# Filling the score stack by two sets of eight heads, adding the output bias on GpSimd, and moving the placing steps

## What was changed

The stack of a sequence is filled by two sets of six copies, for eight heads each: heads with even numbers first, those with odd numbers second, since these are every second partition of the parts. Each set has a semaphore, and TensorE waits for the second set at the third group. The copies of four of the six products need only the first two parts and are issued in slot 1 (first set) and slot 3 (second set); the other two follow in slot 2 and in slot 0 of the next step. In each slot the copy of row maxima is issued before them. The order of heads in the stack, and so in the values and the normalisation, follows. In layers 1 and 2 GpSimd adds the output bias to `f_all` ahead of the attention, in the last slot of the step before, and VectorE adds the projection's result to it in one instruction where it had two. Three of the steps that place a token (`dve_place` 3, 4, 5) stand one slot or some instructions earlier.

```diff
--- before.py
+++ after.py
@@ -116,7 +116,7 @@
         prob1 = sb("prob1", [P, 2, HG, P])
         prob0 = sb("prob0", [P, 2, HG, T])
         oT = sb("oT", [P, 2, NG, T])
-        rden = sb("rden", [P, 2, H])
+        rden = sb("rden", [P, 2, 2, H // 2])
         on = sb("on", [P, 2, 2, P])
         onT = sb("onT", [P, 2, T])
         att = sb("att", [P, 2, 2, P])
@@ -187,7 +187,7 @@
         xT_ps, xT_sb, qk_ps, v_ps = sem("xT_ps"), sem("xT_sb"), sem("qk_ps"), sem("v_ps")
         qkf_sb, split, v_sb = sem("qkf_sb"), sem("split"), sem("v_sb")
         fold_ps, fold_sb, bo_ok = sem("fold_ps"), sem("fold_sb"), sem("bo_ok")
-        stack_dma = [sem("stack_dma0"), sem("stack_dma1")]
+        stack_dma = [[sem(f"stack_dma{par}{half}") for half in range(2)] for par in range(2)]
         row_dma = [sem("row_dma0"), sem("row_dma1")]
         max_ps, max_done, negmax = sem("max_ps"), sem("max_done"), sem("negmax")
         maxT_ps, mT_sb = sem("maxT_ps"), sem("mT_sb")
@@ -199,6 +199,7 @@
         h_ps, gelu_done, y_ps, acc = sem("h_ps"), sem("gelu_done"), sem("y_ps"), sem("acc")
         w1_got, b1_got, w2_got = sem("w1_got"), sem("b1_got"), sem("w2_got")
         top, placed, rank_ps, hk_sb = sem("top"), sem("placed"), sem("rank_ps"), sem("hk_sb")
+        biased = sem("biased")
         x_sent = [sem("x_sent0"), sem("x_sent1")]
         table, pad_dma, zeros_dma = sem("table"), sem("pad_dma"), sem("zeros_dma")
         x_got = [sem("x_got0"), sem("x_got1"), sem("x_got2"), sem("x_got3")]
@@ -290,6 +291,11 @@
 
             return 8 * STACK_DMAS * (i.v + (2 if i.par == 0 else 1))
 
+        def head(position):
+
+            half, n = divmod(position, H // 2)
+            return 2 * n + half
+
         def rows_ready(i, g):
             return 32 * i.v + 16 * (g // 2 + 1)
 
@@ -297,8 +303,8 @@
         def pe_max(i, g, u):
 
             p0 = HG * g
-            if g == 0 and u == 0:
-                pe.wait_ge(stack_dma[i.par], stack_ready(i))
+            if g % 2 == 0 and u == 0:
+                pe.wait_ge(stack_dma[i.par][g // 2], stack_ready(i))
             need(pe, max_done, unit(i, g, u) - 2)
             bk = max_bank[(g + u) % 2]
             q, k = stack[0:SHIFT, i.par, :, 0], stack[0:SHIFT, i.par, :, 1]
@@ -346,7 +352,7 @@
             for kb in range(2):
                 for h in range(HG):
                     o = pv_bank[32 * h:32 * h + 32, kb * P:T]
-                    w = vaug[:, i.par, kb, HG * g + h]
+                    w = vaug[:, i.par, kb, head(HG * g + h)]
                     m = nc.tensor.matmul(o, w, (prob0, prob1)[kb][:, g % 2, h], start=kb == 0, stop=kb == 1,
                                          skip_group_check=True)
             m.then_inc(pv_ps, 1)
@@ -520,7 +526,8 @@
             if t == 0:
                 act.wait_ge(qk_ps, i.v + 1)
                 need(act, split, NSPLIT * (i.v - 1) + 1)
-                need(act, stack_dma[i.par], stack_ready(i) - 16 * STACK_DMAS)
+                for half in range(2):
+                    need(act, stack_dma[i.par][half], stack_ready(i) - 16 * STACK_DMAS)
             for o in (qkf[:, t], parts[:, i.par, t, 0]):
                 nc.scalar.activation(o, pre_bank[:, t * T:(t + 1) * T], ACT.Identity,
                                      bias=bqk_s[:, i.phase, t:t + 1]).then_inc(qkf_sb, 1)
@@ -629,12 +636,12 @@
         def dve_norm(i, qb):
 
             dve.wait_ge(o1_ps, 2 * i.v + qb + 1)
-            o = post_bank[:].rearrange("p (h c) -> p h c", c=32)
+            o = post_bank[:].rearrange("p (s n c) -> p s n c", s=2, c=32)
             need(dve, o2_ps, i.v - 1)
-            nc.vector.reciprocal(rden[:, qb], o[:, :, HD]).then_inc(attn_n, 1)
+            nc.vector.reciprocal(rden[:, qb], o[:, :, :, HD]).then_inc(attn_n, 1)
             dve.wait_ge(attn_n, 4 * i.v + 2 * qb + 1)
-            nc.vector.tensor_tensor(on[:, i.par, qb].rearrange("p (h d) -> p h d", d=HD), o[:, :, 0:HD],
-                                    rden[:, qb].unsqueeze(2).to_broadcast([P, H, HD]),
+            nc.vector.tensor_tensor(on[:, i.par, qb].rearrange("p (n s d) -> p s n d", s=2, d=HD), o[:, :, :, 0:HD],
+                                    rden[:, qb].unsqueeze(3).to_broadcast([P, 2, H // 2, HD]),
                                     ALU.mult).then_inc(attn_n, 1)
 
         def dve_stats(src, st, s, base):
@@ -665,14 +672,15 @@
 
         def dve_residual(i):
 
-            base = NRES * i.v
             dve.wait_ge(o3_ps, i.v + 1)
+            if i.phase > 0:
+                dve.wait_ge(biased, i.v - B + 1)
+                nc.vector.tensor_tensor(pair(f_all, i), post_bank[:, 0:T].rearrange("p (j d) -> p j d", j=2),
+                                        pair(f_all, i), ALU.add).then_inc(res, 2)
+                return
             nc.vector.tensor_tensor(att[:, i.par], post_bank[:, 0:T].rearrange("p (j d) -> p j d", j=2),
                                     bo_s[:, i.phase:i.phase + 1].to_broadcast([P, 2, P]),
                                     ALU.add).then_inc(res, 1)
-            if i.phase > 0:
-                dve.wait_ge(res, base + 1)
-                nc.vector.tensor_tensor(pair(f_all, i), pair(f_all, i), att[:, i.par], ALU.add).then_inc(res, 1)
 
         def summed(i):
 
@@ -841,7 +849,7 @@
             if k == 3 and old:
                 dve_norm(old, 0)
             if k == 3 and placing:
-                dve_place(first, 3)
+                dve_place(first, 5)
             if cur:
                 dve_reduce(cur, k, 1)
             if k == 0 and nxt2 and nxt2.phase == 2:
@@ -855,6 +863,8 @@
             if k == 2 and nxt2:
                 need(dve, pre_rstd, 2 * (nxt2.v - 2) + 2)
                 dve_moments(pre_st, pre_mv[:, nxt2.par], pre_stats, NPRE * nxt2.v)
+            if k == 2 and placing:
+                dve_place(first, 3)
             if k == 2 and ranked:
                 dve_logits(oldest)
             if k == 3 and older and older.phase == 0:
@@ -870,14 +880,12 @@
                 dve_combine(nxt2, 1)
             if k == 2 and older:
                 dve_normalise(older)
+            if k == 2 and placing:
+                dve_place(first, 4)
             if k == 2 and ranked:
                 dve_top(oldest, 0)
             if k == 3 and ranked:
                 dve_top(oldest, 2)
-            if k == 3 and placing:
-                dve_place(first, 4)
-            if k == 3 and placing:
-                dve_place(first, 5)
             if k == 3 and older and older.phase == 0:
                 need(dve, post_rstd, NRSTD * (older.v - 2) + 4)
                 dve_moments(st2, mv2[:, older.par], res, NRES * older.v + 8)
@@ -943,6 +951,13 @@
                 y_got[:, i.par, t, rank], None, y_routed,
                 bass.IndirectOffsetOnAxis(ap=y_at[:, i.par, t, rank:rank + 1], axis=0))\
                 .then_inc(y_fetch[i.par], 16)
+
+        def pool_bias(i):
+
+            pool.wait_ge(xn_ok, 2 * i.v + 2)
+            alone(pool)
+            nc.gpsimd.tensor_tensor(pair(f_all, i), pair(f_all, i),
+                                    bo_s[:, i.phase:i.phase + 1].to_broadcast([P, 2, P]), ALU.add).then_inc(biased, 1)
 
         def pool_slot(step, k):
             nxt, nxt2, older, oldest, first = (item(step, d) for d in (1, 2, -2, -3, -4))
@@ -966,6 +981,8 @@
                 pool_part(nxt)
             if ie:
                 pool_select(ie, ge, 1)
+            if k == 3 and nxt and nxt.phase > 0:
+                pool_bias(nxt)
             nxt3 = item(step, 3) if step_phase(step) == 2 else None
             if nxt3:
                 pool_fetch(nxt3, k)
@@ -979,29 +996,30 @@
                 nc.gpsimd.tensor_copy(hk[:, oldest.par], hn[:, oldest.par]).then_inc(hk_sb, 1)
 
 
+        EARLY_TERMS, LATE_TERMS = (0, 1, 3, 4), (2, 5)
+
         def term_rows(t):
 
             first = t % SPREAD + (t // SPREAD) * SPREAD * HD
             return slice(first, first + SPREAD * (HD - 1) + 1, SPREAD)
 
-        def sp_stack(i, terms):
-
-
+        def sp_stack(i, half, terms):
+
+            if half == 0:
+                sp.wait_ge(split, NSPLIT * i.v + (NSPLIT - 1 if 0 in terms else NSPLIT))
             if 0 in terms:
-                sp.wait_ge(split, NSPLIT * i.v + NSPLIT)
-                need(sp, sT_ps, 12 * (i.v - 2) + 12)
-                alone(sp)
-            qk = parts[:, i.par].rearrange("p w a t -> p (w a) t")
+                need(sp, sT_ps, 12 * (i.v - 2) + 6 * half + 6)
+            alone(sp)
+            heads = slice(half * H // 2, (half + 1) * H // 2)
+            qk = parts[half:P:2, i.par].rearrange("p w a t -> p (w a) t")
             for t in terms:
                 a, b = TERM[t]
-                sp.dma_start(stack[term_rows(t), i.par].rearrange("p h w t -> p (h w) t"),
-                             qk[:, a:b + 4:b + 3 - a]).then_inc(stack_dma[i.par], 16)
+                sp.dma_start(stack[term_rows(t), i.par, heads].rearrange("p h w t -> p (h w) t"),
```

(13 more changed lines are left out.)

## The program it belongs to

```python
x = x + layernorm(attn_plain(layernorm(x)))               # layer 0, w_qkv, w_out, b_out
f = layernorm(x)
for l in range(2):                                        # layers 1 and 2
    f = f + attn(ln(f, ln1), wq[l], wk[l], wv[l], wo[l], biases[l])
    h = ln(f, ln2)
    f = f + (token_moe, seq_moe)[l](h, gate, e_w1, e_b1, e_w2, e_b2)
x = x + layernorm(f)
# attn: softmax(causal(q k^T / sqrt(8))) v, concatenated over 16 heads, @ wo + bo
# moe:  top 2 of 8 gates, softmax of the two, sum of weight * (gelu(h w1 + b1) w2 + b2)
```

## Where the time went without the edit

| | value |
|---|---|
| median of 3 runs | 1254.77 us (1253.03 to 1257.86) |
| the profiled execution, its own time | 1253.16 us |
| its span in the profile | 1251.4 us |
| granted TensorE clock, mean | 0.954 |
| TensorE (PE) busy | 1060.6 us, 85% |
| VectorE (DVE) busy | 980.6 us, 78% |
| ScalarE (ACT) busy | 792.0 us, 63% |
| GpSimd (POOL) busy | 685.8 us, 55% |
| busy in slices of the span (DMA) | 20 to 50% in the first, then mostly 10 to 20% |

### Its profile

The page is one execution under the profiler, slowest core; times in us unless marked ns, Lnnn a source line. Parts: engine busy times, 40 slices in busy tenths (PEclk is TensorE's granted clock), DMA queues, the critical chain, the costliest instruction groups (busy, mean ns, idle before and its releaser), DMA issues. The chain is left out here.

```text
span 1251.4 us, 37899 instructions
## 1 busy us (share of the span) xinstructions
PE 1060.6 (85%) x10453; PEld 789.4 (63%) x10453; DVE 980.6 (78%) x2919; ACT 792.0 (63%) x1908; POOL 685.8 (55%) x1018
## 2 busy tenths in 40 slices
PE   1788999999999999999369997388889889989997
PEld 0565666666666666666269997255656556658986
DVE  3678999999998898899547765368888998876665
ACT  1566777777777767776158886256666666754554
POOL 3345555556656777776723333566676676532332
PEclk9999999999999999999679999589999899989999
DMA  5232111111111221121122222243311212100000
GB/s 144 86 110 78 50 38 42 51 52 53 53 40 45 68 66 52 55 66 43 36 72 67 69 67 74 57 116 99 85 53 53 64 39 67 53 2 10 23 18 21
DMA packets 118053, 73.07 MB, mean 58 GB/s; under 512 B 8384, under 2 KB 112960, under 8 KB 117952
## 3 DMA queue, kind: packets, MB, share of 16 engines
q1 hardware_dynamic: 99296, 53.11, 15.3%
q10 hardware_dynamic: 14560, 10.35, 3.0%
q0 software_dynamic: 4096, 8.40, 2.1%
HBM read 21.68 MB, written 11.60 MB: 27 GB/s over the span
## 5 line engine op out<-in xcount | busy, mean ns | idle before, releaser
L617 DVE TENSOR_REDUCE negm<-bank 128x2 f32<-128x512 f32 (+1 forms) x576 | 389.3, 679 | 82.0 <-PE bank L309 57.0
L505 ACT ACTIVATE prob<-bank 128x512 f32<-128x512 f32 x576 | 339.6, 595 | 127.1 <-PE bank L331 88.8
L898 POOL TENSOR_SCALAR_AFFINE_SELECT prob<-prob 128x512 f32<-128x512 f32 x384 | 248.6, 649 | 172.6 <-ACT prob L505 170.7
L350 PE MATMUL bank<-prob,vaug 128*32 128x256 f32 (+1 forms) x3072 | 168.6, 338 | 4.1 <-ACT oT L511 3.3
L1217 POOL COPY w_job<-w_s 128x512 f32 x104 | 69.1, 665 | 153.4 <-PE bank L1186 152.6
L317 PE MATMUL bank<-stack 126*128 126x256 bf16 x768 | 151.8, 279 | 0.0
L336 PE MATMUL bank<-stack 128*128 128x256 bf16 x768 | 150.8, 278 | 0.9 <-ACT prob L505 0.9
L1208 ACT ACTIVATE prob<-bank,b_job 128x128 f32<-128x128 f32 (+1 forms) x416 | 131.8, 400 | 17.2 <-PE bank L1186 9.9
L1197 PE MATMUL bank<-w_job,prob 128*128 128x128 f32 x1088 | 139.0, 276 | 2.5 <-issue 1.6
L1197 PEld LDWEIGHTS bank<-w_job,prob 128*128 128x128 f32 x1088 | 131.3, 192 | 6.4 <-issue 5.3
L350 PEld LDWEIGHTS bank<-prob,vaug 128*32 128x32 f32 x3072 | 81.5, 110 | 80.7 <-issue 48.9
(11 more groups left out here) (181 smaller groups left out, 2122.0 us busy)
## 6 DMA issues: line engine op xcount, KB each, us to landing
stack<-parts SPq DMA_DIRECT2D x288, 128.0 KB
w_s<-e_w ACTq DMA_DIRECT2D x32, 256.0 KB, 3.0
oT<-x_routed SPq DMA_DIRECT2D x72, 64.0 KB, 1.7
y_routed<-oT SPq DMA_DIRECT2D x36, 128.0 KB, 1.9
stack<-mT SPq DMA_DIRECT2D x192, 4.0 KB
out<-x_all SPq DMA_DIRECT2D x16, 128.0 KB, 1.8
b_all<-e_b ACTq DMA_DIRECT2D x2, 512.0 KB, 8.4
x_routed<-hk,x_at POOLq DMA_INDIRECT x64
```

The costliest lines, as they stand in the source:

```text
L350: m = nc.tensor.matmul(o, w, (prob0, prob1)[kb][:, g % 2, h], start=kb == 0, stop=kb == 1, skip_group_check=True)
L505: nc.scalar.activation(o, s, ACT.Exp, scale=SCALE).then_inc(exp_done, 1)
L617: nc.vector.tensor_reduce(o, s, AX.X, ALU.max, negate=True).then_inc(max_done, 1)
L898: nc.gpsimd.affine_select(out=t, in_=t, compare_op=ALU.is_ge, fill=0.0, base=0, pattern=[[0, HG], [1, P]], channel_multiplier=-1).then_inc ...
```

## Timing with the edit

The edit saved 2.6% of the run time.

| | before | after |
|---|---|---|
| median | 1256.32 us (4 runs) | 1223.42 us (4 runs) |
| lowest to highest | 1253.03 to 1258.11 | 1220.54 to 1225.62 |
| span of the profiled execution | 1251.4 us | 1223.5 us |
| granted TensorE clock, mean | 0.954 | 0.956 |

The kernel is faster: the ratio is 0.974, with a 95% interval of 0.9709 to 0.9771, or 32.9 us between the medians. The kernel before was run again beside each group of experiments, with medians of 1256.51, 1253.70 and 1254.82 us; ratios are against those runs, and one that is given with its interval can differ a little from the quotient of the medians.

A forecast was written before the change was run, and what follows sets the result against it. It took TensorE and VectorE as both close to full, VectorE the likelier limit in the third layer. Gains of 16 + 4 + 4 less 5 made 19 us less, 1236 us, range 1216 to 1254.

The forecast's parts named there:

- one gain: TensorE's 18.5 us of waits for the stack's copies: first eight heads' copies, sent after two parts, return about 4 us.
- The second large term: VectorE's second residual addition (L675) removed: 16 us over 16 third-layer steps, 4 us from 0.25 per second-layer step.
- two costs together: SyncE queue's copies doubled (288 to 576) with rows queued behind, and GpSimd bias beside VectorE's fourth-slot normalisation: 5 us back.
- The strongest way to end slower: Doubled SyncE copies delay rows 0.4 us in 48 steps, hiding VectorE's saving: about 1270 us; slower by over 0.5%: 0.11.
- The placing steps: Moving them shifts small work in 16 steps; the prediction gave it nothing.

## Afterwards

### Why the prediction was right in its total and wrong in its terms

The forecast was 1236 us with a range of 1216 to 1254; 1223.4 was measured. The direction was right and the time lies in the range, but that the sum came near is luck: one gain was put at 4 us and measured 24.7, the other was put at 20 and measured about 6. The whole gain, 32.9 us, is well over the 19 that were forecast.

The main cause of the gain is the filling of the stack (the parts of q and k from which TensorE makes the scores) by two sets of half copies, each behind its slot's row of maxima (the 4 KB copy of negated row maxima of one group of four heads): by themselves, with the residual and the placing steps as before, they took the kernel from 1256.5 to 1231.8 us. This term is the step that failed, by its size. The prediction took 4 of the 18.5 us that TensorE waited for the stack as what the copies for the first eight heads would give back, with no reason for leaving out the other 14.5, and it booked the waits for the rows of maxima, 14.7 us, as a cost that would grow. With the two sets alone the waits for the stack were 4.0 us and those for the rows 8.6. They fell by 14.5 and 6.1 us, together 20.6, and 20.6 us lie between the spans of the two traces (1251.4 and 1230.8). These are not the same microseconds one for one, since all waits of TensorE fell by 14.4 us only (177.5 to 163.1), as others grew. Of the 7.3 us gained from sequence 0 to 5 these two waits make 5.6, from sequence 21 to 31 they fell by 4.6 and the stretch by 3.9, and from 32 to 34 they make only 0.5 of 3.8.

Before, all six copies were issued in the third of four slots, after the third part, and the last had to land before the first slot of the next step. From SyncE's queue in the kernel before, in a step of layer 0 shortly after the last of the expert loads was issued, with TensorE's matmul that waited:

```profile
114.28 1.35 SPq L997 DMA_DIRECT2D stack<-parts  x2
115.99 0.66 SPq L1010 DMA_DIRECT2D stack<-mT  x1
116.70 3.06 SPq L997 DMA_DIRECT2D stack<-parts  x4
```
```profile
123.30 0.39 PE L307 MATMUL bank<-maskneg,identb 128*128 128x512 bf16 x1 [1.06 <-DMA stack<-parts]
```

The last copy was issued at 119.76 and TensorE went on at 123.30. The queue after shows copies of both sets spread over the four slots, with a row ahead of each group:

```profile
149.20 0.66 SPq L1028 DMA_DIRECT2D stack<-mT  x1
149.97 1.31 SPq L1017 DMA_DIRECT2D stack<-parts  x2
153.47 0.66 SPq L1028 DMA_DIRECT2D stack<-mT  x1
154.56 2.63 SPq L1017 DMA_DIRECT2D stack<-parts  x4
157.45 0.66 SPq L1028 DMA_DIRECT2D stack<-mT  x1
158.34 1.30 SPq L1017 DMA_DIRECT2D stack<-parts  x2
```

Three things changed at once here, and no one of them is enough. With the order alone, six whole copies behind the row of the third slot, the kernel took 1344.5 us: the copies went out later, and TensorE waited 98.5 us for the stack. With four of the whole copies a slot earlier as well, all behind the rows, it took 1260.6: the waits for the stack were 7.6 us, but those for the rows 36.4. With half copies in two sets it took 1231.8, with waits of 4.0 and 8.6 us. And with the half copies of the whole change ahead of the rows it took 1451.2. Early whole copies ahead of the rows were not tried.

What the smaller copies add can be read from one and the same place of two kernels. First the whole copies, issued early and behind the rows, then the half copies, both with the matmul that takes up the row:

```profile
461.21 2.67 SPq L998 DMA_DIRECT2D stack<-parts  x4
464.21 0.66 SPq L1009 DMA_DIRECT2D stack<-mT  x1
467.49 0.40 PE L331 MATMUL bank<-stack 128*128 128x128 bf16 x4 [1.12 <-DMA stack<-mT]
```
```profile
446.21 2.72 SPq L1006 DMA_DIRECT2D stack<-parts  x4
449.26 0.65 SPq L1017 DMA_DIRECT2D stack<-mT  x1
451.20 0.39 PE L336 MATMUL bank<-stack 128*128 128x128 bf16 x4
```

Both rows were ready 0.5 to 0.6 us before their issue, and the four copies ahead took 2.7 us to issue in both. Behind four whole copies TensorE had to wait, and went on 3.28 us after the row was issued; behind four half copies it went on after 1.94 us, without a wait. So the row is held up on its way and not at its issue, which points to the bytes of the larger copies ahead of it. What comes on top from TensorE's waiting for only the first eight heads, and from the second eight going out over two more slots, was not separated. Nor was it at the start, where the stack's copies share the DMA engines with the loads of expert weights: in a single run with these loads moved away, and the stack filled as before, sequences 0 to 5 took 85.0 us in place of 90.1, the whole kernel 1254.0.

The second large term, 20 us for VectorE's shorter residual (16 in layer 2, 4 in layer 1), was too large by a factor of three or more. The instruction went as read: an addition with 1247 ns on average disappeared, and the one that stayed takes 414 ns. But with the residual and its bias changed alone nothing was gained (1263.1 us beside 1256.5). TensorE's waits for what VectorE makes of the maxima fell from 54.9 to 27.5 us, and its waits for the rows rose from 14.7 to 45.0; in SyncE's queue two whole copies stood ahead of the row of the third slot, which in the step that was looked into went out 1.5 us after it was ready. On top of the two sets the residual is worth 6.3 us (1231.8 to 1225.5; 4.6 against the kernel before as it ran beside each), and in the traces all of it lies in layer 2. There the same exchange took a part: the waits for the maxima fell from 53.9 to 35.3 us and those for the rows rose from 8.6 to 16.9. VectorE itself did not keep all that it was given either. Of its groups in the kernel with the two sets alone, whole span:

```profile
L681 DVE TENSOR_TENSOR f_all<-f_all,att 128x256 f32<-128x256 f32 (+1 forms) x32 | 39.9, 1245 | 3.3 <-DVE att L676 2.8
...
L799 DVE SCALAR_TENSOR_TENSOR f_all<-y_got,weight_all,f_all 128x128 f32<-128x128 f32 (+1 forms) x64 | 20.4, 359 | 18.9 <-DMA y_got<-y_routed,y_at 18.3 <-issue 0.4
L669 DVE TENSOR_SCALAR hn<-f_all,post_mv,post_r 128x128 f32<-128x128 f32 (+1 forms) x64 | 19.9, 353 | 6.3 <-POOL post_r L897 5.9
```

and in the kernel with the two sets and the residual, placing not moved:

```profile
L631 DVE CAST mparts<-negm 128x8 bf16<-128x8 f32 x192 | 73.1, 381 | 8.9
L801 DVE SCALAR_TENSOR_TENSOR f_all<-y_got,weight_all,f_all 128x128 f32<-128x128 f32 (+1 forms) x64 | 28.2, 480 | 22.9 <-DMA y_got<-y_routed,y_at 22.4
...
L670 DVE TENSOR_SCALAR hn<-f_all,post_mv,post_r 128x128 f32<-128x128 f32 (+1 forms) x64 | 22.2, 388 | 12.4 <-POOL post_r L899 12.0
```

The 43.2 us of the second addition are gone. In their place the combination of expert results takes 7.8 us more and waits 4.0 more for its gather, the normalisation takes 2.3 more and waits 6.1 more for the root that GpSimd works out, and the cast of the maxima takes 8.2 more (64.9 us before that): 28.4 us of the 43.2. How much of these 28.4 us reached the end was not measured.

The prediction took off 5 us for two costs together. The first, rows of maxima held up by twice as many copies, did not come: the doubled copies cost as much to issue as whole ones (0.66 us each), and with the two sets alone the waits for the rows fell to 8.6 us. That they are 19.6 us after the whole change comes with the shorter residual, as above. The second, GpSimd's bias beside VectorE's work, shows in the slower instructions; what it cost the whole by itself was not measured. The strongest way to end slower, rows held up by the doubled copies until the kernel takes about 1270 us, did not happen because the rows were issued first; with the copies issued first it did, and the kernel took 1451.2 us in place of 1223.4.

The placing steps were given nothing, and no gain of theirs can be shown: with these steps left where they were the kernel took 1225.5 us, with them moved 1223.4, within the intervals, and in the traces layer 1 from sequence 21 to 31 is 2.7 us longer with them moved. Moving them did take GpSimd's wait for the token addresses from 14.0 to 1.2 us, and VectorE's cast of the chosen experts went from 2.6 to 10.4 us and its normalisation for q and k from 24.6 to 29.1.

The Trainium skill, page "SBUF — State Buffer", section "SBUF: two separate sides", says that a VectorE instruction with two SBUF inputs and a GpSimd instruction that reads SBUF take one pair of ports in turn, each for a whole instruction. This case's traces agree with it: in the kernel before, the addition with two SBUF inputs took 424 to 2141 ns for one and the same shape, 425 ns where no GpSimd instruction ran beside it (at 1123.53 us), and the one with a PSUM input takes 408 to 425.

### What to carry to other kernels

Where one queue serves both large copies needed a step later and small ones needed in the next slot, issue the small ones first, the large ones as early as their inputs allow, and cut the large ones so that a small one does not travel behind many bytes; try these together, since one of them alone can be far worse than none. Where the engine that limits the kernel waits for a late transfer, start from the whole of the listed wait and give a reason for each part that is not to come back; here 14.5 of 18.5 us did. Time taken off an engine counts only after the next thing in each slot has been checked: here the row's way through the queue, then a gather and a GpSimd result that were hidden before.

### What the runs showed of the hardware

A half copy (64 KB) took as long to issue on SyncE as a whole one (128 KB): 2.63 us for four against 2.62. The delay from the end of issue to use was large beside that, 3.4 us in the kernel with the order alone (171.48 to 174.84) and 3.5 in the kernel before (119.76 to 123.30). The Trainium skill, page "DMA: Bandwidth & Descriptors", section "Queues, rings and completion order", says that SyncE's copies go through one ring on each DMA engine, and that each DMA engine consumes descriptors in ring order. The traces agree with it: a 4 KB row issued behind four copies of 128 KB reached TensorE 3.28 us after its issue, and one behind four copies of 64 KB at most 1.94 us after it.

Moving two copies, 1.35 us of issue, behind a row in the queue made the kernel 90.8 us slower, which over 48 steps is 1.9 us each. The granted clock fell with it, 0.94 in the stretch from 60 to 280 us of that kernel against 1.00 before (the upper level, 2.4 GHz, all the time), after TensorE had stood idle at the start of each sequence, and its mean was 0.938; with the rows last it was 0.884, against 0.954 before. What the clock took can be estimated for the first: TensorE's waits grew by 71.0 us (177.5 to 248.5) and its busy time by 24.5 for the same 10453 matmuls (1060.6 to 1085.1), together 95.5 of the 95.8 us between the spans. With the rows last the same two grew by 145.2 us (157.0 to 302.2) and some 85 (1048.5 to 1133.2, of which a part is records missing from the first trace), of 224.0 between the spans.
